# Three chunks of edges per eight nodes, read from near their first edge, in a graph network kernel

### What does this kernel compute?

```python
def _egnn_conv(x, src, dst, edge_attr, W_msg, W_edge, W_root, b):
    msg = x[src] @ W_msg + edge_attr @ W_edge
    agg = jax.ops.segment_max(msg, dst, num_segments=x.shape[0])
    agg = jnp.where(jnp.isneginf(agg), 0.0, agg)
    return agg + x @ W_root + b
def _mean_agg(x, src, dst, n_nodes):
    summed = jax.ops.segment_sum(x[src], dst, num_segments=n_nodes)
    deg = jax.ops.segment_sum(jnp.ones((src.shape[0],), x.dtype), dst, num_segments=n_nodes)
    return summed / jnp.maximum(deg, 1.0)[:, None]
def _sage_conv(x, src, dst, W_self, W_neigh, b):
    return x @ W_self + _mean_agg(x, src, dst, x.shape[0]) @ W_neigh + b

h = jnp.maximum(_layernorm(x), 0.0)
c1 = leaky_relu(_egnn_conv(h, ...)); x = x + leaky_relu(_egnn_conv(c1, ...))
h = jnp.maximum(_layernorm(x), 0.0)
h = relu(_sage_conv(h, ...)); x = x + _sage_conv(h, ...)
```

### Which lines change?

A window has three chunks (WCH is 3) instead of four. The packed edge list has a row of 128 sources and 128 destinations at every 32nd edge instead of every 128th. Per block, one gather brings the chunk in which the window's first edge lies; VectorE counts in it the edges of earlier nodes, rounds the first edge down to a multiple of 32, and three gathers read the window from there. The one-hot rows, the low parts, the keys and the windows' matmuls go over three chunks, and the test that a window holds its edges is made against 384 edges from the start.

```diff
-WCH = 4
+WCH = 3
...
-EROWS = CHUNKS + WCH
+ALIGN = 32
+PER_ROW = CHUNK // ALIGN
+EROWS = EP // ALIGN + (WCH - 1) * PER_ROW + 1
...
-                for b in range(WB):
-                    pool.wait_ge(rows_known, b + 1)
-                    for r in range(WCH):
+                for n in range(WB + 2):
+                    if n < WB:
+                        pool.wait_ge(rows_known, n + 1)
                         pool.indirect_dma_start(
...
+                            krow[:, n, 0, :], None, edges_packed,
+                            bass.IndirectOffsetOnAxis(ap=row_idx[:, n, 0:1], axis=0)).then_inc(krow_in[n], 16)
+                    if n >= 2:
+                        pool.wait_ge(starts_known, n - 1)
+                        for r in range(WCH):
+                            pool.indirect_dma_start(
+                                krow[:, n - 2, r, :], None, edges_packed,
+                                bass.IndirectOffsetOnAxis(ap=row_idx[:, n - 2, r:r + 1], axis=0)).then_inc(krow_in[n - 2], 16)
...
-                        last = hot_row(i - 1, c, g, k)
-                        if k == CPG - 1:
+                        if k < WCH:
+                            last = hot_row(i - 1, c, g, k)
+                        if k == WCH - 1:
                             last.then_inc(wins_hot, 1)
...
+            def find_start(b):
+
+                at = slice(b, b + 1)
+                dve.wait_ge(krow_in[b], 16)
+                link(nc.vector.tensor_scalar(k_hit[:, 0, :], krow[:, b, 0, CHUNK:2 * CHUNK], win_node_f[:, at], 0.0,
+                                             ALU.is_lt, ALU.add, accum_out=start_n[:, at]))
+                link(nc.vector.scalar_tensor_tensor(row_at[:, 0, at], row_of[:, at], float(CHUNK), start_n[:, at], ALU.mult, ALU.add))
+                link(nc.vector.tensor_copy(start_i[:, at], row_at[:, 0, at]))
+                link(nc.vector.tensor_scalar(start_row[:, at], start_i[:, at], 5, None, ALU.logical_shift_right))
+                nc.vector.tensor_scalar(start_f[:, at], start_row[:, at], float(ALIGN), None, ALU.mult)
+                nc.vector.scalar_tensor_tensor(row_idx[:, b, :], iota_k[:, 0:WCH], float(PER_ROW), start_row[:, at].to_broadcast([P, WCH]),
+                                               ALU.mult, ALU.add).then_inc(starts_known, 1)
...
-                nc.vector.scalar_tensor_tensor(cnt_w[:, b, :], row_at[:, 0, b:b + 1].to_broadcast([P, WIN]), float(CHUNK),
-                                               cnt_w[:, b, :], ALU.mult, ALU.add).then_inc(cnts_made, 1)
+                nc.vector.tensor_tensor(cnt_w[:, b, :], start_f[:, b:b + 1].to_broadcast([P, WIN]), cnt_w[:, b, :], ALU.add).then_inc(cnts_made, 1)
...
+                    if 0 <= b - 2 < WB:
+                        find_start(b - 2)
...
-    both = [np.concatenate([v, np.full(more, PADN, v.dtype)]).reshape(EROWS, CHUNK) for v in (src, dst)]
+    at = np.arange(EROWS)[:, None] * ALIGN + np.arange(CHUNK)[None, :]
+    both = [np.concatenate([v, np.full(WIN_CAP, PADN, v.dtype)])[at] for v in (src, dst)]
```

More of the change, by code:

```diff
@@ L134, in gnn_kernel @@
         row_at = sb("row_at", [P, 2, WB])
+        row_of = sb("row_of", [P, WB])
         row_idx = sb("row_idx", [P, WB, WCH], i32)
+        start_n = sb("start_n", [P, WB])
+        start_i = sb("start_i", [P, WB], i32)
+        start_row = sb("start_row", [P, WB], i32)
+        start_f = sb("start_f", [P, WB])
         agg = sb("agg", [P, B, D])
@@ L202, in gnn_kernel @@
             k_hit = sb("k_hit", [P, WCH, CHUNK], bf16, edges)
-            iota_i = k_loc[:, :, :].rearrange("p r e -> p (r e)")[:, 0:KEYS + 1]
+            iota_i = krow[:, WB - 1, :, :].rearrange("p r e -> p (r e)")[:, 0:KEYS + 1]
             line = sb("line", [P, CHUNKS + 1], i32, edges)
@@ L207, in gnn_kernel @@
             row_i = row_first[:, :].bitcast(i32)
+            past_routed = sb("past_routed", [P, 1600], scope=edges)
             turns_only = ExitStack()
@@ L253, in gnn_kernel @@
         rows_known = sem("rows_known")
+        starts_known = sem("starts_known")
         krow_in = [sem(f"krow_in{b}") for b in range(WB)]
@@ L570, in _ @@
             store_table(0)
-            sp.wait_ge(rows_known, WB)
+            sp.wait_ge(starts_known, WB)
             sp.dma_start(row_at[0:P - 1, 1, :], row_at[1:P, 0, :]).then_inc(nexts_in, 16)
@@ L688, in gather_keys @@
             def gather_keys():
-                for b in range(WB):
-                    pool.wait_ge(rows_known, b + 1)
-                    for r in range(WCH):
+                for n in range(WB + 2):
+                    if n < WB:
+                        pool.wait_ge(rows_known, n + 1)
                         pool.indirect_dma_start(
-                            krow[:, b, r, :], None, edges_packed,
-                            bass.IndirectOffsetOnAxis(ap=row_idx[:, b, r:r + 1], axis=0)).then_inc(krow_in[b], 16)
+                            krow[:, n, 0, :], None, edges_packed,
[6 more added lines that the diff above has]
+                                bass.IndirectOffsetOnAxis(ap=row_idx[:, n - 2, r:r + 1], axis=0)).then_inc(krow_in[n - 2], 16)
             def reduce_kept():
@@ L1007, in copy_keys @@
                         o[:, b * P * WCH:(b + 1) * P * WCH].rearrange("p (w r) -> p r w", r=WCH),
-                        ps_keys[bank].rearrange("p (r w) -> p r w", r=WCH))
+                        ps_keys[bank][:, 0:WCH * P].rearrange("p (r w) -> p r w", r=WCH))
                 last.then_inc(keys_copied, 1)
@@ L1712, in edge_loop_ends @@
                             dve.wait_ge(nexts_in, 32)
-                            link(nc.vector.tensor_tensor(bad_w[:, :], row_at[:, 1, :], row_at[:, 0, :], ALU.subtract))
-                            link(nc.vector.tensor_scalar(bad_w[:, :], bad_w[:, :], float(WCH - 1), None, ALU.is_gt))
+                            link(nc.vector.tensor_tensor(bad_w[:, :], row_at[:, 1, :], start_f[:, :], ALU.subtract))
+                            link(nc.vector.tensor_scalar(bad_w[:, :], bad_w[:, :], float(WIN_CAP), None, ALU.is_gt))
                             link(nc.vector.scalar_tensor_tensor(bad_w[:, :], win_node_f[:, :], float(N), bad_w[:, :], ALU.is_lt, ALU.mult))
@@ L1747, in count_by_rows @@
                 link(nc.vector.tensor_scalar(rbase[:, :], rcnt[:, :], -1.0, 0.0, ALU.add, ALU.max))
-                nc.vector.tensor_copy(quot[:, :], rbase[:, :]).then_inc(more_rows_known, 1)
+                nc.vector.tensor_scalar(quot[:, :], rbase[:, :], float(PER_ROW), None, ALU.mult).then_inc(more_rows_known, 1)
                 dve.sem_inc(more_rows_used, 1)
@@ L1752, in count_by_rows @@
                     if r == 0:
-                        dve.wait_ge(krow_in[b], 16 * WCH * (t // (WCH * WB) + 1) + 16 * min(WCH, NT - t))
+                        dve.wait_ge(krow_in[b], 16 * (WCH * (t // (WCH * WB) + 1) + 1) + 16 * min(WCH, NT - t))
                     nc.vector.tensor_scalar(k_hit[:, 0, :], krow[:, b, r, CHUNK:2 * CHUNK], node_f[:, t:t + 1], 0.0,
@@ L1818, in keys @@
                 first = win_node[:, b:b + 1]
-                dve.wait_ge(krow_in[b], 16 * WCH)
+                dve.wait_ge(krow_in[b], 16 * (WCH + 1))
                 nc.vector.tensor_tensor(k_loc[:, :, :], d_part,
@@ L1871, in _ @@
                         link(nc.vector.tensor_scalar(row_flag[:, :], row_first[:, :], win_node_f[:, b:b + 1], 0.0, ALU.is_lt, ALU.add,
[L1872 to L1875, removed]
+                                                     accum_out=row_of[:, b:b + 1]))
+                        link(nc.vector.tensor_scalar(row_of[:, b:b + 1], row_of[:, b:b + 1], -1.0, 0.0, ALU.add, ALU.max))
+                        nc.vector.tensor_scalar(row_idx[:, b, 0:1], row_of[:, b:b + 1], float(PER_ROW), None, ALU.mult).then_inc(rows_known, 1)
+                    if 0 <= b - 2 < WB:
+                        find_start(b - 2)
             edge_loop_ends()
@@ L1925 @@
     a["dst_line"] = np.stack([line[p * CHUNKS:(p + 1) * CHUNKS + 1] for p in range(P)])
-    more = WCH * CHUNK
-    both = [np.concatenate([v, np.full(more, PADN, v.dtype)]).reshape(EROWS, CHUNK) for v in (src, dst)]
+    at = np.arange(EROWS)[:, None] * ALIGN + np.arange(CHUNK)[None, :]
+    both = [np.concatenate([v, np.full(WIN_CAP, PADN, v.dtype)])[at] for v in (src, dst)]
     a["edges_packed"] = np.concatenate(both, axis=1)
```

### What did one profiled run look like?

One profiled execution on the slowest core, in us unless ns is written; L12 is line 12 of the kernel. 1 busy time (PEld: TensorE's weight loads), 2 busy tenths in 40 slices (PEclk: granted clock), 3 DMA queues, 4 the chain that ended last, 5 costly groups with the idle time before them and its releaser, 6 DMA issues.

```text
span 4245.0 us, 116463 instructions
## 1 busy us (share of the span) xinstructions
PE 3696.4 (87%) x32992; PEld 2723.0 (64%) x32992; DVE 3101.0 (73%) x10974; ACT 2365.7 (56%) x6898; POOL 2648.3 (62%) x2692
## 2 busy tenths in 40 slices
PE   5436589999999999958999999999999995999999
PEld 5213366666666766656666666676666665777777
DVE  4878888988888988819898898898898885111111
ACT  3544567767767777726776776677676764000000
POOL 5676777777777777667777777777777765000000
PEclk9666799999999999959999999999999995999999
DMA  4334344455445454434455444545445543766776
GB/s 135 90 102 125 107 151 139 151 160 158 140 150 160 145 159 154 143 102 127 143 153 159 151 149 150 160 144 160 147 145 159 157 146 84 275 240 230 272 275 218
DMA packets 222301, 670.06 MB, mean 158 GB/s; under 512 B 77458, under 2 KB 83873, under 8 KB 202753
## 3 DMA queue, kind: packets, MB, share of 16 engines
q1 hardware_dynamic: 123348, 451.80, 31.0%
q0 software_dynamic: 84992, 132.32, 14.2%
q10 hardware_dynamic: 13612, 82.69, 4.8%
HBM read 419.69 MB, written 246.90 MB: 157 GB/s over the span
## 4 chain that ended last, share of the span: by engine, by line
PE 46%; DVE 14%; issue 13%; DMA 13%; POOL 10%; ACT 2%; DVEq 1%; SPq 0%; ACTq 0%; POOLq 0%
PE psum L1110 14%; PE psum L1179 13%; DMA rows<-table,idx 8%; POOL rows L614 7%; PE psum L1241 6%; PE psum L1169 5%; PE psum L1190 5%; DMA slabs<-new_slab 4%; DVE scanned L1510 3%; DVE win_key L1494 3%; POOL agg L684 2%; PE psum L1086 2%; DVE rank_hot L1671 2%; DVE psum L1501 1%; ACT lo_off L888 1%
## 5 line engine op out<-in xcount | busy, mean ns | idle before, releaser
L614 POOL DMA_INDIRECT rows<-table,idx x2512 | 2481.9, 988 | 858.6 <-issue 714.8
L1494 DVE TENSOR_SCALAR win_key<-iota_k,keyT 128x392 bf16<-128x392 f16 x3200 | 1059.2, 331 | 7.5 <-issue 7.5
L888 ACT ACTIVATE lo_off<-iota_k,loT 128x128 f16<-128x128 f16 x3200 | 1023.5, 396 | 51.7 <-issue 45.1
L1510 DVE SCALAR_TENSOR_TENSOR scanned<-scanned,maskf,psum 128x96 f32<-128x96 f32 x3232 | 985.4, 305 | 5.5
L1241 PE MATMUL psum<-win_key,win_lo 128*128 128x392 bf16 x3200 | 685.6, 338 | 230.9 <-DVE win_key L1494 219.8
L1241 PEld LDWEIGHTS psum<-win_key,win_lo 128*128 128x128 bf16 x3200 | 296.6, 99 | 653.7 <-issue 303.6
L1169 PE MATMUL psum<-w_edge,attr 128*128 128x384 f32 x1620 | 699.0, 520 | 11.9 <-DMA attr<-in_attr_s_dram 10.9
L1179 PE MATMUL psum<-tparts,xs 128*128 128x288 bf16 x4410 | 608.7, 293 | 47.0 <-ACT gone L933 46.3
L1501 DVE TENSOR_TENSOR psum<-rows,psum 128x384 f32<-128x384 f32 x628 | 349.4, 556 | 398.4 <-DMA rows<-table,idx 172.9
L1190 PEld LDWEIGHTS psum<-gone,xs 128*128 128x128 bf16 x12960 | 570.7, 98 | 64.3 <-issue 40.4
L1179 PE MATMUL psum<-tparts,hot_odd 128*128 128x288 bf16 x4508 | 600.4, 287 | 12.5 <-issue 12.5
(11 more groups left out here) (182 smaller groups left out, 1990.0 us busy)
## 6 DMA issues: line engine op xcount, KB each, us to landing
slab<-slabs SPq DMA_DIRECT2D x100, 1568.0 KB, 6.6
scanned_rows<-scanned SPq DMA_DIRECT2D x202, 768.0 KB
slabs<-new_slab ACTq DMA_DIRECT2D x50, 1568.0 KB
route<-routes SPq DMA_DIRECT2D x186, 320.0 KB
attr<-in_attr_s_dram SPq DMA_DIRECT2D x204, 256.0 KB
rows<-table,idx POOLq DMA_INDIRECT x2512, 2.5
table<-msg SPq DMA_DIRECT2D x20, 240.0 KB
out_dram<-xs ACTq DMA_DIRECT2D x9, 240.0 KB
```

The lines of the kernel that those rows point to most:

```text
L614: pool.indirect_dma_start(rows[:, g, k, :], None, table, bass.IndirectOffsetOnAxis(ap=idx[:, g, k:k + 1], axis=0)).then_inc(landed(c, g)[0 ...
L888: last = nc.scalar.activation(lo_off[:, r, :], iota_k[:, 0:P], ACT.Abs, bias=loT[:, ds(at + r, 1)], scale=-1.0)
L1494: return nc.vector.tensor_scalar(win_key[:, w % 2, r, :], iota_k[:, 1:], keyT[:, ds(at, 1)], None, ALU.is_equal)
L1510: nc.vector.scalar_tensor_tensor(scanned[:, par, s, :], before, m, ps_e[g][:, k * D:(k + 1) * D], ALU.add, ALU.max).then_inc(stepped, 1)
```

### How fast was the old version?

| stretch (us) | what | PE busy | VectorE busy | ScalarE busy | GpSimd busy | granted PE clock |
|---|---|---|---|---|---|---|
| 150 to 600 | first loop, keys and routes being made | 259.72 | 375.32 | 235.93 | 319.79 | 0.71 |
| 700 to 1690 | first loop, routed | 935.78 | 880.34 | 702.54 | 746.18 | 0.99 |
| 1860 to 3480 | second loop | 1501.72 | 1404.76 | 1119.95 | 1218.19 | 0.97 |
| 3480 to 4245 | mean convolutions on slabs | 695.59 | 155.25 | 85.09 | 86.45 | 0.92 |

### What was expected?

The prediction took GpSimd's gathers to bound the routed turns; 20 us from waits, 15 from shorter gathers and 18 before routing, less 6 in the opening, made 47 us saved: 4212 us, range 4165 to 4240 us.

### Did it help?

The edit saved 1.4% of the run time.

The changed kernel took 4199.88 us (median of four, 4184.09 to 4205.38) against 4257.3 us before: a ratio of 0.9861, 95% interval 0.983 to 0.9892. The profiled execution has a span of 4197.5 us against 4245.0.

What follows compares the result with a forecast made beforehand.

Steps and rivals of the forecast that it cites:

- the gain from shorter gathers: Routed turns: part of the 52 ns a gather is longer beside a busy VectorE comes back, 15 us of 112.
- The first half: Routed turns, about 180 of 202: GpSimd's 12 gathers a turn set the time, 15.6 us a turn.
- The second half: Routed turns: 1.3 us of VectorE and at most 1.3 us of TensorE dropped per turn mostly become idle time.
- The small waits: Routed turns: 0.01 us of idle time before each of 2160 gathers goes, about 20 us saved.
- The turns before routing, and the opening: Before routing, GpSimd's 32 us of waiting shrinks, 18 us saved; in the opening, extra VectorE operations delay the table, 6 us lost.
- The key passes: Before routing: counting operations shrink by a quarter, about 0.15 us in each of 12 operations in seven blocks, 13 us.
- The searches for each window's first edge: Opening normalisation: seven start searches add about 1 us of VectorE a block and delay the table by some 6 us.
- the fewer compares: Before routing: dropped one-hot compares raise the 13 us saved on counting operations to 18 us.
- The way to a slower kernel that the prediction named: Routed turns: TensorE gets the lower clock in one of twenty, its 14 us doubles, about 4320 us; slower had chance 0.08.

### Why the time came out in the predicted range, and which steps were wrong

The prediction was 47 us saved; 57 were measured. That the two are close is luck: the gain from shorter gathers was put far too low, and a loss that the prediction did not have took most of the difference back.

**What bound the routed turns.** (These are the turns, about 180 of 202, in which GpSimd gathers three of the four groups.) The prediction said that GpSimd's gathers bound them and that the relief of TensorE, VectorE and ScalarE would mostly turn into idle time. The first half held: with VectorE's fourth compare alone put back, four turns of the second loop took 62.71 us against 60.97 without it and 62.61 before the change, and 36 ns more in each of the 48 gathers of four turns are 1.73 us of that. The second half was too simple. With the fourth matmul and ScalarE's part alone put back, four turns took 61.61 us in the first loop and 62.10 in the second, and the kernel 48 us more; in the first loop VectorE then waited 70.2 us for the windows' matmuls. Two limits lay within about 1 us per four turns of each other, and the change lowered both. Whether the second is TensorE's or ScalarE's was not separated.

**How much of the gathers' length would come back.** This term was mis-sized. The prediction shared the 52 ns, by which a gather beside a busy VectorE is longer than beside an idle one, evenly among 30 two-byte compares a turn and gave the four that go 15 us. The gather fell from 985 to 959 ns in the first loop, and from 992 to 962 ns in the second where nothing stalled: 28 ns times 2160 gathers, 60 us, four times the term. Putting only those compares back brought it to 998 ns. The Trainium skill, in "SBUF — State Buffer", section "Who interferes with whom", says that VectorE in its two-port modes, which `tensor_scalar` can enter, holds the port pair that it shares with GpSimd. The traces agree with that in direction; in which mode this compare ran, no run shows. They also show that one compare's part is not an even share. Of the second loop's gathers 27% took over 1.0 us before the change, 12% without the fourth compare and 29% with it put back; in that last kernel the fourth compare overlapped a gather of over 1.0 us for 186 ns on average, and any other for 53 ns. Why these four weigh so much was not tried.

**The small waits.** This term, 20 us, came as sized. The idle time before a gather fell from 0.323 to 0.307 us in the first loop and from 0.312 to 0.308 in the second where nothing stalled, about 20 us in all.

**The turns before routing, and the opening.** Predicted were 18 us saved and 6 us lost. The start of the sixth slab store, with one store every four turns, came 27.8 us earlier in the changed kernel, and 31.8 us earlier in a kernel that is the same up to there; so 4 us of this are not the change's. The key passes, which turn the gathered edges into keys, came as sized: 133 ns less for a counting operation (553 against 686), in 12 operations of seven blocks, 11 us. The searches for each window's first edge delayed the table gathers by 1.0 us instead of 6: VectorE had 6.3 us more work in the first 80 us, but it waited less for ScalarE's standard deviations (10.5 us before, 4.3 after, between 20 and 75 us). That leaves more than the 5 us that were allowed for the fewer compares. Putting the compares back, with 28 small memsets in the same stretch, made it only 4 to 8 us longer, so where the rest comes from is open.

**What the prediction did not have.** Each time the second routed loop jumped back to its head (a pass is four turns), VectorE stopped for 4.7 to 6.4 us after its first instruction, 22 times between 2020 and 3440 us. Four turns there took 63.29 us instead of 60.97; much of the rest of the stop took the place of waits for gathers, which fell to 68.3 us in this stretch, against 122.7 where nothing stalled. With 16 one-column memsets ahead of this loop, and nothing else, the stall was gone and the kernel took 4140.2 us instead of 4199.9. So the place of the loop in VectorE's program, which the change had moved, cost 60 us, as much as the whole measured gain. The trace shows what VectorE waited for: the DMA queue that brings instructions had 296 records with the stall and 272 without it, 24 fewer for 24 stops, and VectorE went on 1.87 to 1.95 us after such a record started, at each of the 22. The Trainium skill, in "Runtime: NRT & Kernel Launch", section "Instruction fetch mechanics", says that prefetch is sequential and that a taken branch to a page outside a two-page window waits for a DMA fetch of it. The traces fit that: at the head of a pass VectorE is idle for 2.4 to 3.1 us, before the change, after it and with the 16 memsets, and goes on about 2.2 us after a record of the same queue. The second stop is longer because its record starts later: 2.9 to 4.5 us after VectorE went idle, against 0.6 us at the head. The slab store's transfers are under way at that time; that they hold the record back is likely but was not tried.

**The main cause, then.** VectorE's fourth compare per window had been lengthening GpSimd's gathers, and the gathers set the pace of the routed turns. Without the misplaced loop the change is worth about 117 us (4257.3 to 4140.2), or 108 us between the two profiled executions (4245.0 to 4136.7): 75 us in the routed turns of the two loops (1189.7 - 1154.4 and 1502.8 - 1463.3), 32 us up to the sixth store, 3 between the loops, and 1 lost behind them. It gave 57 because 60 went to a stall that no dependency of the program asks for. The way to a slower kernel that the prediction named, a lower granted clock in the routed turns, showed only a trace: from 2020 to 3440 us the clock was 0.95 of full speed in the stalled loop, 0.97 without the stall and 0.99 before. Its price was also added up wrong: one turn in twenty is nine turns, and nine times 14 us on top of 4212 us are 4338 us, not 4320.

### What carries over to other kernels?

When work is dropped from a long loop, compare the same loop at each place where it stands in the program: two copies that ran alike before and differ after point at the place and not at the work. An idle time at the head of a loop pass that the profile puts on no releaser can be tried cheaply by a few empty instructions ahead of the loop, and the records of the instruction queue show whether it was a wait for instructions. And when the busiest-looking engine is relieved, look for the next limit first: here GpSimd's pace and that of TensorE and ScalarE lay about 1 us in 62 apart.

### What did the runs show that was not expected?

Sixteen memsets of one column, run once, made the kernel 60 us faster, with 24 records fewer in the instruction queue. The stall follows the program: it stands after the first instruction of the second loop's pass in the changed kernel, after the second instruction of the first loop's pass in the kernel with the compares put back (5.61 us, ending at 728.09 us), and in part, about 2 us a pass, in the first loop with 74 memsets ahead of it. One compare per group on VectorE, 331 ns long, lengthened GpSimd's gathers by 36 ns on average (962 to 998 ns) and the turns by 2.9%.
